# Expert weights in six pieces of 256 KB, one at a time, in a fused attention and mixture-of-experts kernel

**Profiler page.** How to read it: one execution, slowest core, us unless ns; L and a number is a source line. 1 busy time by engine, 2 the same in 40 slices (tenths; PEclk the granted TensorE clock), 3 DMA queues, 4 the chain that set the end, 5 groups by cost and what they waited for, 6 DMA issues and landing times.

```text
span 58.2 us, 2999 instructions; the slowest of 8 cores (56.6 to 58.2 us)
## 1 busy us (share of the span) xinstructions
PE 49.7 (85%) x1268; PEld 38.1 (65%) x1268; DVE 41.4 (71%) x174; ACT 39.4 (68%) x91; POOL 34.5 (59%) x48
## 2 busy tenths in 40 slices
PE   3998989997179999974999999999999999998600
PEld 1553568853064879754879879759788796698500
DVE  1976337999939999779986386936927999058860
ACT  0530499389959699699779779599973564996000
POOL 4918851077766899992573998064997007994000
PEclk9999999999999999999999999999999999999999
DMA  0696800899300000000000000000000100100001
GB/s 0 151 148 197 232 30 0 298 326 332 132 3 11 0 11 6 0 17 0 0 11 0 0 11 0 0 11 0 0 11 0 45 11 0 45 0 17 0 10 35
DMA packets 1885, 3.06 MB, mean 53 GB/s; under 512 B 592, under 2 KB 1488, under 8 KB 1744
## 3 DMA queue, kind: packets, MB, share of 16 engines
q1 hardware_dynamic: 1440, 2.41, 13.6%
q10 hardware_dynamic: 432, 0.46, 3.3%
HBM read 2.67 MB, written 0.20 MB: 49 GB/s over the span
## 4 chain that ended last, share of the span: by engine, by line
PE 52%; DVE 13%; issue 8%; DMA 8%; ACT 7%; POOL 5%; ACTq 1%; DVEq 0%
PE ps L903 16%; PE ps L912 16%; DMA wqk_in<-in_wqk 8%; ACT hid L382 6%; PE ps L786 5%; PE ps L833 4%; DVE score L505 4%; DVE row_sum L513 2%; PE ps L878 2%; PE ps L859 2%; DVE row_max L509 2%; PE ps L843 2%; POOL prob L299 2%; POOL score L294 2%; PE ps L869 1%
## 5 line engine op out<-in xcount | busy, mean ns | idle before, releaser
L382 ACT ACTIVATE hid<-ps,const 128x256 f32<-128x256 f32 x48 | 18.6, 495 | 4.7 <-PE ps L903 4.7
L912 PEld LDWEIGHTS ps<-w_sb,hid 128*64 128x64 f32 x384 | 11.8, 138 | 1.8 <-ACT hid L382 1.5
L912 PE MATMUL ps<-w_sb,hid 128*64 128x64 f32 x384 | 12.6, 223 | 0.2 <-ACT hid L382 0.2
L903 PE MATMUL ps<-z,w_sb 64*64 64x256 f32 x192 | 11.6, 379 | 0.0
L277 POOL TENSOR_TENSOR b_parts<-b_all,wexp 128x512 f32<-128x512 f32 x6 | 6.2, 1056 | 5.5 <-DVE wexp L591 5.5
L299 POOL TENSOR_TENSOR prob<-prob,row_inv 128x512 f32<-128x512 f32 x6 | 6.3, 1042 | 3.7 <-DVE row_inv L517 3.5
L903 PEld LDWEIGHTS ps<-z,w_sb 64*64 64x64 f32 x192 | 6.8, 133 | 2.4
L294 POOL TENSOR_TENSOR score<-score,row_max 128x512 f32<-128x512 f32 x6 | 6.3, 1042 | 3.4 <-DVE row_max L509 3.4
L607 DVE SCALAR_TENSOR_TENSOR x_all<-ps,wexp,x_all 128x64 f32<-128x64 f32 x22 | 5.2, 277 | 4.2 <-PE ps L912 4.0
L833 PE MATMUL ps<-keys,z_both 64*64 64x256 f32 x48 | 3.9, 388 | 1.8 <-issue 1.7
L747 PE MATMUL ps<-warm 128*64 128x256 f32 x12 | 4.4, 540 | 1.0 <-DVE warm L640 1.0
(11 more groups left out here) (77 smaller groups left out, 86.0 us busy)
## 6 DMA issues: line engine op xcount, KB each, us to landing
w_sb<-in_w SPq DMA_DIRECT2D x1, 1024.0 KB, 6.2
w_sb<-in_w SPq DMA_DIRECT2D x1, 512.0 KB, 8.3
wqk_in<-in_wqk ACTq DMA_DIRECT2D x2, 160.0 KB, 4.4
wgvo_in<-in_wgvo SPq DMA_DIRECT2D x1, 320.0 KB, 4.3
mask_bias<-in_mask SPq DMA_DIRECT2D x1, 192.0 KB, 3.7
x_all<-in_x ACTq DMA_DIRECT2D x1, 128.0 KB, 2.7
out<-x_all SPq DMA_DIRECT2D x2, 64.0 KB, 1.6
x_all<-in_x SPq DMA_DIRECT2D x1, 64.0 KB, 2.4
```

What stands on the lines that cost most here:

```text
L382: last = a_.activation(hid[:, m, e, :], pair_of(HIDDEN, u)[:, e, GT * f:GT * f + GT], ACT.Gelu, bias=col(K_B1 + 2 * (m % BP) + e))
L903: last = t_.matmul(dst[half(b), e, GT * f:GT * f + GT], w1_sb[half(e), c:c + C], z2[half(e), g, :], start=True, stop=True)
L912: last = t_.matmul(y_ps(u, k)[half(i), e, :], hid[:, 2 * u + f, e, tok], w2_sb[:, 2 * (2 * (u % EP) + f) + e, :], start=(f == 0), stop=(f ...
```

**Starting point.**

| what | value |
|---|---|
| time, median of 3 runs | 60.66 us (60.32 to 60.91) |
| the profiled execution's own time | 60.35 us |
| its span on the slowest core (core 1) | 58.2 us |
| spans of cores 0 to 7 | 58.0, 58.2, 57.2, 57.1, 57.0, 57.3, 56.6, 57.2 us |
| busy: PE, DVE, ACT, POOL | 49.7, 41.4, 39.4, 34.5 us |
| instruction queues, packets and MB | 10 and 0.16; 3 and 0.02 |
| waits for no shown event ("issue") on the chain of waits | 8.4% of the span |
| issue of `w1`, `w2` | 8.1 and 8.5 us |
| DMA share, core 1: 8 to 11, 11 to 14, 14 to 17 us | 0.20, 0.98, 0.35 |
| DMA rate in the same stretches | 57, 336, 137 GB/s |
| longest issue wait of PE between 8 and 30 us, cores 1, 3 | 1.7, 0.5 us |

**Reference program.**

```python
x = x + attention(_ln_c(x))                  # 8 heads of 32, softmax over the 64 rows, sigmoid gate, Wo
t = _to_tokens(x)
t = t + _L0_ffn_ref(_ln_t(t), ...)

def _L0_ffn_ref(x, Wg, bg, W1, b1, W2, b2):  # E = 8 experts, D = 64, hidden 256
    gate_logits = xf @ Wg + bg
    top_w, top_i = jax.lax.top_k(gate_logits, 2)
    top_w = jax.nn.softmax(top_w, axis=-1)
    w_dense = jnp.sum(jax.nn.one_hot(top_i, E) * top_w[..., None], axis=1)
    for e in range(E):
        h = jax.nn.gelu(xf @ W1[e] + b1[e], approximate=False)
        out = out + w_dense[:, e:e + 1] * (h @ W2[e] + b2[e])
```

**Change tried.**

`w1` is split into four column ranges (one for each unit of two experts) and `w2` into two ranges of blocks, each 256 KB. SyncE issues them in the order w1, w1, w2, w1, w1, w2, and waits for each to land before the next is issued. TensorE waits, in the first group's units, for the pieces that each unit reads.

```diff
             sp.wait_ge(wgvo_loaded, 16)
-            sp.dma_start(w1_sb[:, :], w1).then_inc(w1_loaded, 16)
-            sp.dma_start(w2_sb[:, :, :], w2).then_inc(w2_loaded, 16)
+            for half_of in range(2):
+                for pair in (2 * half_of, 2 * half_of + 1):
+                    cols = slice(2 * F * pair, 2 * F * pair + 2 * F)
+                    sp.dma_start(w1_sb[:, cols], w1[:, cols]).then_inc(w1_loaded, 16)
+                    sp.wait_ge(w1_loaded, 16 * (pair + 1))
+                blocks = slice(NBLK // 2 * half_of, NBLK // 2 * half_of + NBLK // 2)
+                sp.dma_start(w2_sb[:, blocks, :], w2[:, blocks, :]).then_inc(w2_loaded, 16)
+                sp.wait_ge(w2_loaded, 16 * (half_of + 1))
...
                 pe.wait_ge(z2_ready, g + 1)
-                if u == 0:
-                    pe.wait_ge(w1_loaded, 16)
+                if u < EP:
+                    pe.wait_ge(w1_loaded, 16 * (u + 1))
...
                 pe.wait_ge(gelu_done, 2 * u + 2)
-                if u == 0:
-                    pe.wait_ge(w2_loaded, 16)
+                if u < EP:
+                    pe.wait_ge(w2_loaded, 16 * (u // 2 + 1))
```

**Effect.** New time over old: 1.021, so slower.

The changed kernel takes 62.30 us (median of 4 runs, 61.43 to 62.97), against 60.68 us (4 runs, 60.32 to 60.91) for the kernel before. The ratio is 1.021, with a 95% interval from 1.014 to 1.028: the change makes the kernel slower by about 2%. The profile after is of that execution, whose core 7 lost some clock; in the three others the slowest core spans 60.2, 60.2 and 59.3 us.

What follows compares the result with a forecast made beforehand. The prediction took TensorE and VectorE taking turns in the attention part as the bound. Slowest core from 58.2 to 57.3-57.8 us, with 0.2 us for what the others gain: 60.66 - 0.7 = 59.95 us, range 59.3 to 60.9 us.

Steps and rivals of the forecast that it cites:

- the term for what pieces in flight until 27 us would cost: Weight transfers up to the first expert product at 28.5 us: the longer transfer should cost nothing on the path.
- the sum behind 59.95 us: Whole kernel: 60.66 - 0.7 = 59.95 us, with slowest core at 57.3 to 57.8 us and 0.2 us for the others.
- the opposing case: Stretch from 17 to 28 us: later code packets fall behind pieces, about 0.8 us each; about 61.4 us; over 1% slower: 0.1.
- the hole of 1.65 us ahead of the fourth score product: TensorE on the slowest core, ending at 16.39 us: taken for a code packet coming late behind 1.5 MB of weights.
- removing this hole gives back at most 0.96 us: Slowest core, attention part: VectorE sat idle for only 0.96 us, so at most 58.2 to 57.2 us.
- six pieces of 3.2 us each: Weight transfers from 8.1 us on: 256 KB pieces, about 3.2 us from issue to landing, the last near 27.3 us.

**Why the prediction was wrong.**

The change was forecast to bring 0.7 us (59.95 us) and cost 1.6 us (62.30 us). The step that failed is the term for what pieces in flight until 27 us would cost: the sum behind 59.95 us put it at nothing, since no product needs the weights before 28.5 us, and the opposing case put it at about 0.8 us a piece. The main cause is that the pieces stay in flight until 26 to 30 us instead of 15 to 16 us, where they meet the later packets of TensorE's program code. On the slowest core the packet due at about 21 us came at 23.7 us, and TensorE stood idle for 3.02 us ahead of the attention product of tile 2, where the kernel before has at most 0.46 us. Issuing one whole transfer of 512 KB so that it flows at that moment, in the kernel before, costs 3.3% (62.92 us, about 1.0 us of it through a lowered clock behind the hole); issuing the same transfer 2 us earlier costs nothing measurable (ratio 0.994, 0.984 to 1.003). Holding the last two of the six pieces back until after that packet takes the loss from 2.1% to 0.5% (0.0 to 1.0%).

Point by point:

- The prediction took the hole of 1.65 us ahead of the fourth score product for a code packet behind 1.5 MB of weights. That was right. Before, the first packet ran from 14.0 to 14.9 us on the slowest core, inside a flow of weights that lasted to 16.3 us, and TensorE went on 1.5 us after it; after, it comes between 9.6 and 10.7 us on all eight cores and none waits there. The Trainium skill, "Runtime: NRT & Kernel Launch", Instruction fetch mechanics, has each engine's program fetched in blocks of 16 KiB over a DMA queue of its own; the trace agrees, with ten packets of 16 KB in 0.16 MB. The same section of the Trainium skill calls crossing such a block mostly hidden; here it was not, by 3.02 us.
- It said that removing this hole gives back at most 0.96 us, since VectorE waited only so long. The size holds. On the core with the hole of 1.65 us, the transpose ahead of the attention product of tile 2 starts at 22.59 us instead of 23.62 us; TensorE was already 0.26 us ahead before the hole, so about 0.8 us came back. On the core with a hole of 1.10 us nothing did (22.69 us against 22.64 us).
- It said that six pieces of 3.2 us each land by 27.3 us, before they are needed. That was nearly right: a piece took 3.1 us in the middle (3.6 us on the slowest core), the last landed between 26.1 and 30.6 us by core, and no product waited for weights on any of them.
- It named as the way to the other side that later code packets fall behind one or two pieces at about 0.8 us of flow each, with a time of 61.4 us. This is what happened; it was mis-sized, and slower by over 1% was given a chance of one in ten. The 0.8 us was 256 KB at the 330 GB/s of the one large block. A piece alone flows more slowly: the 48 pieces of the eight cores took 1.2 to 3.6 us from first to last packet, 1.8 us in the middle. On three of the five cores with an idle time above 1 us the code packet started only in the last 0.7 us of the piece; on the two others it started earlier but took 1.8 and 1.9 us instead of 0.9 to 1.3 us. It ended 1.0 to 3.4 us later than in the kernel before. So a small piece ahead of the packet did not mean a small delay, and splitting made six occasions of one.
- The Trainium skill, "DMA: Bandwidth & Descriptors", Queues, rings and completion order, has each DMA engine turn from one queue to the next only after a whole packet of descriptors. By that rule a code packet on one engine waits for the piece's share on it. The trace agrees where code packets start at the end of a flow, and also where the code packet came first: in three flows of the changed kernel 9 of the 144 packets of the piece, 16 KB or a sixteenth of it, started only when the code packet ended (at 11.2 and 18.3 us on core 7, at 19.95 us on core 0). Which engine carried which packet, these traces don't tell.
- Not seen at all: there is no slack at that place. The kernel before already waits 0.24 to 0.46 us there on five of eight cores, all put down to "issue", so a packet that comes later there makes TensorE wait longer. The place that lost its hole, about 8 us earlier, had slack: four cores waited there before, for 0.40 to 1.65 us, and two of them, at 0.83 and 1.10 us, still spanned 57.2 us.
- Not seen either: the time is that of the slowest of eight cores. Several code packets, on each of eight cores, now meet a piece or not by a few tenths of a microsecond. Three cores finished in 57.3 to 57.6 us, and the five others in 58.2 to 60.8 us.
- In the profiled execution the long idle time was followed by 3.5 us at a clock of 0.51 on the slowest core, which cost about 1.4 us more. This is an addition and not the cause: in two of the three other executions of the changed kernel the slowest core had a mean granted clock of 1.000 and 0.991 and still spanned 60.2 and 59.3 us, against 58.2 us before; in the third it had 0.972 and spanned 60.2 us, and two cores at 1.000 spanned 59.7 us.

What stays open: whether the last 0.5% of the kernel with two pieces held back is a loss at all; why, on the slowest core, the code packet due at 20.3 us did not run before the piece began to flow at 21.4 us; and what sets off the low clock. With all six pieces issued at once the times spread from 60.39 to 64.52 us, about as those of the kernel before do (60.48 to 64.11 us); 6 of its 10 executions and 10 of 24 of the kernel before have a core with a mean granted clock of 0.972 or less. With two pieces held back none has one in the 11 executions other than the profiled one, and the median of all its executions is 61.24 us, against 61.69 us for the kernel before beside it.

**What to carry to other kernels.**

Look in the DMA queues for the program's own code packets, and in the chain for waits put down to "issue": where they stand just ahead of work on the path, keep weight transfers from flowing when the packet is due. Here it counted when bytes flowed, more than how large a piece was: the same 512 KB cost 2.3 us more when they were issued about 2 us later. A prefetch that is spread out "because there is time" takes a place in every stretch that it crosses, and on eight cores one unlucky core sets the time. Whether another kernel has slack where its code packets come has to be read from its own trace.

**What the runs showed of the hardware that was not expected.**

- TensorE goes on 1.3 to 1.7 us after the end of the 16 KB code packet it waited for: thirteen waits, in the changed kernel and in the kernel with `w2` issued after the sixth score product, from 1.29 us to 1.68 us.
- A 256 KB transfer, issued when the one ahead had landed, flows in 1.2 to 3.6 us, 1.8 us in the middle (about 145 GB/s), where 1.5 MB in one block moved at 336 GB/s between 11 and 14 us.
- A wait put down to another engine can be one for code: in the changed kernel three waits of 1.06 to 1.65 us were named after a ScalarE copy; on core 5 it had ended 1.0 us before TensorE went on.
- Idle times of TensorE of 3.02, 2.30 and 1.69 us were followed by a granted clock of about 0.5 for some 3.4 us; others of 2.37, 1.92 and 1.65 us were not. After the 3.02 us the clock fell 1.8 us into the work that followed; with the 1.69 us it fell 0.15 us before TensorE went on.
